# Expert layer of an audio tower: row blocks of 256 in place of 384

## What was changed

BLK goes from 384 to 256, so SPT (tiles of 128 rows in a block) goes from 3 to 2, NB from 49 to 70, and the rows that the loop goes through from 18,816 to 17,920. EARLY goes from 8 to 12 blocks (3,072 rows both times). The places of fetches and stores are moved, which makes the chunks behind the loop (LATE) 12 to 15 in place of 11 to 15, and the fetches behind the loop those of chunks 13 to 15 in place of 14 and 15. The table rows in PSUM stand 80 words apart in place of 64, since a row now has 70 entries, and one staging area gets a size of its own.

```diff
-BLK = 384
+BLK = 256
 SPT = BLK // 128
 NB = (TOP * NTOK + NE * (BLK - 1)) // BLK
...
-EARLY = 8
+EARLY = 12
...
-FETCH_AT = [n + 6 + c % 2 for c, n in enumerate(NEEDED)]
-STORE_AT = [FETCH_AT[c] + 5 + c % 2 for c in range(NC)]
+FETCH_AT = [n + 9 + c % 2 for c, n in enumerate(NEEDED)]
+STORE_AT = [FETCH_AT[c] + 6 + c % 2 for c in range(NC)]
...
-        pool_mem = sb("pool_mem", [128, 4 * SPT * ROW + 2 * BLK + 2 * SPT * C])
+        pool_mem = sb("pool_mem", [128, max(4 * SPT * ROW, 4 * FF + TOP * TPC * ROW)])
...
-                    ins = nc.tensor.matmul(bank[7][0:1, 64 * (j + 1) + lo:64 * (j + 1) + hi], tb_vals[0:n, j:j + 1],
+                    ins = nc.tensor.matmul(bank[7][0:1, 80 * (j + 1) + lo:80 * (j + 1) + hi], tb_vals[0:n, j:j + 1],
...
-                experts_of, first_of, live = (bank[7][0:1, 64 * j + lo:64 * j + hi] for j in (1, 2, 3))
+                experts_of, first_of, live = (bank[7][0:1, 80 * j + lo:80 * j + hi] for j in (1, 2, 3))
...
-                    step(V.tensor_tensor(tb_late[:, :, :], view(banks, 1, 512 * 7 + 64 * 4, [64, len(LEVELS)], [1, EARLY]),
+                    step(V.tensor_tensor(tb_late[:, :, :], view(banks, 1, 512 * 7 + 80 * 4, [80, len(LEVELS)], [1, EARLY]),
```

## What the kernel has to compute

```python
h = tok(x)                                        # 5-tap window, relu, batch norm
h = h + attn(layernorm(h))                        # 16 heads, 13 neighbours
xf = layernorm(h)                                 # 8064 x 128
probs = softmax(xf @ Wg + bg)                     # 8 experts
mask = top 2 of probs
for e in range(8):                                # W1[e] 128x512, W2[e] 512x128
    y = gelu(xf @ W1[e] + b1[e]) @ W2[e] + b2[e]
    out = out + (probs * mask)[:, e:e + 1] * y
h = h + out
```

## The kernel as it stood

| | before |
|---|---|
| median of 3 runs | 738.99 us |
| profiled execution, its own time | 739.99 us |
| its span | 737.7 us |
| TensorE busy, whole span | 625.7 us (85%) |
| VectorE busy | 630.2 us (85%) |
| ScalarE busy | 423.8 us (57%) |
| GpSimd busy | 535.4 us (73%) |
| first gelu of a block starts, last one starts | 497.6 us, 714.0 us |
| VectorE, mean of one: 819 elements (L1551), 384 elements (L1865) | 1005 ns, 554 ns |
| ScalarE, mean of one: 819 elements (L1185), 384 elements (L1363) | 837 ns, 583 ns |

### One profiled run, no edit

How to read it: one execution, slowest core, us unless ns; L and a number is a source line. 1 busy time by engine, 2 the same in 40 slices (tenths; PEclk the granted TensorE clock), 3 DMA queues, 4 the chain that set the end, 5 groups by cost and what they waited for, 6 DMA issues and landing times.

```text
span 737.7 us, 16175 instructions
## 1 busy us (share of the span) xinstructions
PE 625.7 (85%) x5095; PEld 414.3 (56%) x5095; DVE 630.2 (85%) x1275; ACT 423.8 (57%) x1001; POOL 535.4 (73%) x487
## 2 busy tenths in 40 slices
PE   6876659998989889988899878849999999999980
PEld 3434225554556455554555445636788877777760
DVE  4755978999999899999999998847888999999985
ACT  3459733455534564445543443046777899998871
POOL 5546963663898878988889878666777777767673
PEclk9996978999999999999999988769999999999995
DMA  6534210000000110001100016225433565556624
GB/s 189 163 113 133 86 58 1 1 1 1 26 18 16 30 30 19 19 23 30 29 18 16 27 30 258 65 74 160 107 93 97 158 176 151 146 143 171 169 70 127
DMA packets 76656, 59.79 MB, mean 81 GB/s; under 512 B 8654, under 2 KB 70711, under 8 KB 76064
## 3 DMA queue, kind: packets, MB, share of 16 engines
q1 hardware_dynamic: 65216, 40.34, 19.7%
q0 software_dynamic: 11360, 18.43, 8.3%
HBM read 31.80 MB, written 28.30 MB: 81 GB/s over the span
## 4 chain that ended last, share of the span: by engine, by line
PE 45%; DVE 38%; ACT 6%; issue 5%; DMA 3%; POOL 1%; DVEq 0%; SPq 0%; POOLq 0%; ACTq 0%
DVE qk L1512 9%; PE banks L858 9%; DVE chan L1551 6%; PE banks L847 4%; PE banks L1054 3%; PE banks L1056 3%; PE banks L1055 3%; PE banks L1070 3%; PE banks L1068 3%; PE banks L1072 3%; DVE banks L1528 2%; DVE mx L1526 2%; PE banks L1042 2%; DVE p_lo L1542 2%; DVE sm L1533 2%
## 5 line engine op out<-in xcount | busy, mean ns | idle before, releaser
L422 POOL TENSOR_TENSOR chan<-chan 128x504 f32<-128x504 f32 (+1 forms) x87 | 139.2, 1622 | 53.7 <-DVE chan L1551 51.2
L1551 DVE TENSOR_TENSOR chan<-banks,v 128x819 f32<-128x819 f32 x128 | 125.5, 1005 | 16.9 <-PE banks L858 13.8
L672 POOL DMA_INDIRECT slots<-xrow,idx x96 | 96.0, 999 | 34.2 <-issue 33.6
L1363 ACT ACTIVATE chan<-banks,cols 128x384 f32<-128x384 f32 x196 | 103.9, 583 | 13.1 <-PE banks L1056 10.4
L1865 DVE SCALAR_TENSOR_TENSOR chan<-chan 128x384 f16<-128x384 f32 x196 | 104.5, 554 | 3.1 <-ACT chan L1370 0.9
L1068 PE MATMUL banks<-qk,chan 128*128 x588 | 101.2, 219 | 0.8 <-DVE chan L1865 0.8
L1072 PE MATMUL banks<-qk,chan 128*128 x588 | 101.2, 219 | 0.0
L1070 PE MATMUL banks<-qk,chan 128*128 x588 | 101.1, 219 | 0.0
L858 PE MATMUL banks<-p_hi,head_expand 128*128 128x504 f16 (+1 forms) x256 | 68.2, 360 | 37.6 <-ACT p_hi L1181 22.6
L1512 DVE TENSOR_TENSOR qk<-banks,k 128x2772 f32<-128x2772 f32 (+1 forms) x32 | 93.9, 2936 | 3.7 <-ACT q_copy L1242 3.7
L730 POOL DMA_INDIRECT results<-bias,ids x72 | 77.9, 1082 | 25.3 <-issue 21.9
(11 more groups left out here) (247 smaller groups left out, 1490.4 us busy)
## 6 DMA issues: line engine op xcount, KB each, us to landing
pool_mem<-slots SPq DMA_DIRECT2D x49, 198.0 KB
qk<-results SPq DMA_DIRECT2D x32, 252.0 KB
pool_mem<-in_L_ffn_W_dram SPq DMA_DIRECT2D x16, 256.0 KB, 3.2
w_halves<-pool_mem SPq DMA_DIRECT2D x32, 128.0 KB, 2.1
out_dram<-tokens SPq DMA_DIRECT2D x16, 252.0 KB
qk<-in_x_dram SPq DMA_DIRECT2D x15, 256.0 KB, 4.2
qk<-w_halves SPq DMA_DIRECT2D x1, 3072.0 KB, 12.8
slots<-pad POOLq DMA_DIRECT2D x8, 198.0 KB, 3.5
```

The source lines that it names most:

```text
L422: return eng.tensor_tensor(into, into, more, ALU.add)
L672: pool.indirect_dma_start(out=slots, out_offset=bass.IndirectOffsetOnAxis(ap=idx[i % 4][:, j, at + t:at + t + 1], axis=0), in_=xrow[j][buf ...
L1363: nc.scalar.activation(act32[u % 2][:, BLK * i:BLK * i + BLK], bank[i][:, 0:BLK], ACT.Gelu_apprx_tanh, bias=b1_c[:, bass.ds(e * FC + i, 1) ...
L1551: V.tensor_tensor(view(pv, C, SUB * g, [CT, KS], [1, SUB]), by_key(4 + 2 * (g % 2)), view(v[par], C, LP * b + SUB * t, [1, KS], [1, SUB]), ...
```

## Timing with the edit

The kernel now needs 5.7% more time.

The kernel with blocks of 256 takes 781.6 us (median of four runs, 779.3 to 783.8) where the kernel before takes 738.8 us (median of four): ratio 1.057, 95% interval 1.054 to 1.060. The profiled executions span 779.7 and 737.7 us.

What follows compares the result with a forecast made beforehand. The prediction took TensorE to bound the expert loop before, and ScalarE and VectorE after. Its sum was 739 + 15 (loop at 3.3 us a block) - 4 (shorter end) = 750 us, between 736 and 768.

Steps and rivals of the forecast that it cites:

- the load: Expert loop: VectorE, ScalarE and GpSimd keep fixed costs per instruction, now paid 70 times; all four engines at 2.9 to 3.2 us.
- TensorE's work falls by 10 us over the loop: Expert loop: transposes and matmuls fall by a third to 2.87 us a block, 201 us for 70 blocks against 211.
- The bound moves to VectorE and ScalarE: Expert loop: the bound leaves TensorE; VectorE takes 3.1 us a block with the adds of results, ScalarE 3.2 us.
- An allowance for engines that wait for each other: Expert loop: waits within a block and bursts of adds make 3.3 us a block, 231 us against about 216, +15.
- The adds come in bursts: Expert loop: adds of results come in bursts, one reason given for taking 3.3 us a block; no size of its own.
- The end gives 4 us back: After the loop: two scatters a block, not three, before the last fetch, and shorter filling and draining, about -4 us.
- A lower clock if TensorE waits: Expert loop: a waiting TensorE could be granted a lower clock, pushing the total up to 765 us.
- The strongest way to the other side: Expert loop: durations overlap more, 3.05 us a block, loop 213 us, total 732 us; chance of faster 0.12.

## Looking back

### Why the prediction was wrong

The side was right (slower), the size was not: 750 us forecast, 768 at most, 781.6 measured where the kernel before takes 738.8. The main cause of the outcome is that a block of 256 rows takes much longer than TensorE's share of it, for two reasons of about equal weight.

The first is waiting. Blocks in which no results are weighed are paced by a closed chain through three engines, 3.44 us a block: VectorE ends the lower half of a block's input, TensorE's sequencer reads the block's expert number and TensorE starts the inner matmuls, ScalarE does the first gelu, VectorE makes that gelu's upper and lower halves and then the next block's lower input half. And where results are weighed, ScalarE stands before a fetch that has not landed. Moving the register read of TensorE ahead of the wait in front of it cut the blocks on the chain from 3.44 to 3.14 us without touching any engine's work, and leaving out 0.20 us of VectorE's work cut them by 0.15 us where that work stood on the chain and by nothing where it stood off it. With the weighing moved one block behind its place, and nothing else, the kernel took 771.9 us, 9.7 us less. With the read moved, the lower input half made first and the weighing two blocks later, the kernel took 759.5 us: 22 of the 43 us were back.

The second is the load, the forecast's own reason, and it is read from traces and not taken away by a run. In that last kernel the 64 blocks behind the first five took 213 us, where 43 blocks took 190 us before. VectorE full at 3.13 us a block makes 10.7 us of that, and ScalarE full at 3.48 us in the blocks with weighing another 8 (estimates: 64 x 3.13 - 189.6, and 24 x 0.35). The rest of some 5 us is single long blocks; in two of them VectorE waited 0.90 and 1.82 us for earlier scatters to land. The first five blocks took 23.0 us there and 25.6 before.

**TensorE's work falls by 10 us over the loop (70 x 2.87 against 49 x 4.30).** This was never the bound. The nearest to it are single steps of 2.88 us with the lower input half made first, each followed by one of 3.30.

**The bound moves to VectorE and ScalarE, at 3.1 and 3.2 us a block.** This step failed for the kernel as it was measured: its blocks were paced by the chain at 3.44 us. VectorE's work was sized well: 44.6 us busy in 15.5 undisturbed blocks is 2.88 us, forecast 2.86 without the adds. ScalarE's was not: I took 0.075 us off for 128 elements less, from two lines with different functions; the gelus of the same line fell from 583 to 479 ns, 0.104 us. And I spread the weighing over all blocks, where it fills ScalarE for 3.48 us in 24 of them and is absent from the others. But busy time was not what paced the blocks. I read TensorE's clean chain before as "TensorE is the bound" and shrank the work, without laying the dependences of one block end to end. That could have been done on the trace of before: VectorE's lower input half of a block started at 563.16 us and the next at 567.37, and the way between them led over the read, the inner matmuls (from 564.88), gelu 0 (565.82) and its two halves. Of that only the elementwise and matmul parts shrink with the rows; the read (0.31 + 0.15 us on TensorE's sequencer) and the hand-overs do not, and it went from about 4.1 us needed (an estimate from those rows) to 3.47 while TensorE's work went from 4.30 to 2.87.

The Trainium skill states the slopes behind this step (Vector Engine (DVE) Microarchitecture Reference, "Measured stream behaviour on trn2"): on VectorE 1.0417 ns per column and about 75 ns per instruction after queue overlap, and on ScalarE 0.833 ns per column. The trace agrees: operations of 256 elements start 0.34 us apart on VectorE where they queue, and 128 elements took 104 ns off a gelu, 0.81 ns each.

**An allowance for engines that wait for each other brings the block to 3.3 us, 231 us in all.** This is the term that was mis-sized. From first to last gelu it was 260 us, 29 us more, against a total missed by 32 us. By the starts of the lower input half it went so: the first five blocks 22.9 us (before: 25.6 us, so hardly less although the blocks are a third smaller); 40 blocks without weighing 3.52 us each; 24 blocks with weighing 3.99 us each. Against 3.3 us a block that is 6, 9 and 17 us more. Of the blocks with weighing, 3.47 to 3.50 us is ScalarE alone, whose timeline shows block and weighing back to back (650.43 to 653.90 us, no idle time); the rest is some 12 us, 9 of them in the six blocks that begin a group and wait for a fetch of results, and some 3 us in four blocks at a lower clock. What holds the first five blocks up no run took apart; TensorE was granted the lower of its two clock levels at the start of the loop in both kernels (0.50 from 494 to 498 us before, from 498 to 501 us after).

**The adds come in bursts.** I named them and did not look at their source. The weighing stands a fixed number of blocks behind the fetch, and the blocks got shorter: in one comparable pair ScalarE came to it 4.49 us after the issue of the fetch, not 5.57, while the weighing started some 6 us after the issue in both kernels. With the weighing moved by one block the kernel took 771.9 us, a ratio of 1.043 for 1.057.

**The end gives 4 us back.** It did: from the last gelu to the end 19.7 us, before 23.7.

**A lower clock if TensorE waits.** It came, and was small: over the small gaps of the chain the granted clock stayed at 1.00 (529 to 583 us), but behind two of the six fetch waits it fell (0.57 from 681 to 685 us, 0.66 from 742 to 747 us; before, 1.00 from 511.5 to 714 us). The four blocks there took 16.8 us in place of four times 3.50, so some 3 us of the 43. With the weighing one block later it was 1.00 from 520 to 750 us.

**The strongest way to the other side: 3.05 us a block, 732 us.** With both changes of order and the weighing two blocks later, undisturbed blocks took 3.13 us, close to it, and the kernel still took 759.5 us: it leaves out that ScalarE needs 3.48 us where it weighs, and what the first five blocks take (23.0 us).

### What to carry to other kernels

Before a tile is made smaller in a software pipeline, follow one item around the loop: from the end of one step in an engine's fixed order to the same step of the next item, with the register reads and hand-overs on the way. If that way, with only its data part shrunk, is longer than the new work of the busiest engine, it sets the time, and changes of order bring more than less work does. Distances that are counted in items (a fetch so many blocks ahead of its use) have to be recounted in microseconds. And work that comes in bursts has to be laid on the blocks that carry it: an average over all blocks hides that one engine is full in some of them.

### What the runs showed of the hardware

A gap that the profile calls "issue" can be a dependence. The sequencer of TensorE stood at a semaphore wait until VectorE's result came, and the read of a value from memory behind it (0.31 us in most blocks and 0.78 at most, then 0.15 us of register work) began some 0.1 us after that result. The matmuls queued behind it, so nothing in the list of waits named VectorE. With the read ahead of the wait, the same list shows the wait by its name (`PE banks L1042 <- DVE xnT L1853`, 19.5 us from 580 to 755 us, against 7.2 us with the read behind the wait), though the weight loads ahead of the transposes still stand under "issue". The Trainium skill describes the mechanism (Perfetto Trace Analysis, "Sequencer Loop"): engine instructions are pushed into a queue, control instructions are executed by the sequencer itself. The rows of line 1077 agree with it; how far ahead the sequencer can run was not measured here.

The granted clock fell behind some fetch waits. With blocks of 256, gaps of 0.2 to 0.3 us on TensorE in every block left it at 1.00 from 529 to 583 us; behind gaps of 1.37 and 1.36 us it fell to 0.57 and 0.66 over the next 4 to 5 us, but not behind every fetch wait. The two kernels in which ScalarE stood before no fetch from 530 to 740 us were granted 1.00 over that stretch.
